# Cross-attention values: row sums folded into the 32-row remainder's weights, two 64-row products in two banks, and VectorE's first low-query block ahead of the normalisation

**Trace summary.** How to read it: one execution, slowest core, us unless ns; L and a number is a source line. 1 busy time by engine, 2 the same in 40 slices (tenths; PEclk the granted TensorE clock), 3 DMA queues, 4 the chain that set the end, 5 groups by cost and what they waited for, 6 DMA issues and landing times.

```text
span 2147.6 us, 25115 instructions
## 1 busy us (share of the span) xinstructions
PE 1886.0 (88%) x6814; PEld 920.4 (43%) x6815; DVE 1248.0 (58%) x2669; ACT 739.0 (34%) x1406; POOL 627.5 (29%) x588
## 2 busy tenths in 40 slices
PE   5699999899997669999997689999999996779997
PEld 3344444444442424444444344444444443534443
DVE  5656666765661689999987535444544234634433
ACT  3153344334333755555453232233222321311110
POOL 2043334324324116666666211011101001511111
PEclk8799999999998669999999889999999998589999
DMA  5100100100000893000001000000000004532220
GB/s 164 36 30 7 36 29 6 36 17 1 15 10 1 271 378 116 0 0 0 0 0 44 0 1 1 1 0 1 1 0 0 1 0 180 199 97 76 79 80 32
DMA packets 57211, 104.51 MB, mean 49 GB/s; under 512 B 14382, under 2 KB 18478, under 8 KB 55216
## 3 DMA queue, kind: packets, MB, share of 16 engines
q1 hardware_dynamic: 51456, 86.75, 12.3%
q0 software_dynamic: 5680, 16.85, 2.0%
HBM read 51.60 MB, written 53.82 MB: 49 GB/s over the span
## 4 chain that ended last, share of the span: by engine, by line
PE 64%; DVE 13%; issue 11%; POOL 6%; ACT 4%; DMA 0%; DVEq 0%; ACTq 0%; POOLq 0%; SPq 0%
PE bank L520 9%; PE bank L626 8%; PE bank L1512 6%; PE bank L1528 4%; DVE mtmp L829 3%; PE bank L1087 3%; PE bank L598 3%; PE bank L603 3%; PE bank L601 2%; PE bank L567 2%; PE bank L604 2%; PE bank L1105 2%; PE bank L1071 2%; PE bank L537 2%; PE bank L573 1%
## 5 line engine op out<-in xcount | busy, mean ns | idle before, releaser
L520 PE MATMUL bank<-xnT,wq 128*128 128x512 f32 x512 | 249.5, 622 | 4.3 <-ACT xnT L690 1.5
L338 POOL TENSOR_TENSOR probs<-probs,mk_a 128x512 f32<-128x512 f32 x128 | 162.7, 1298 | 266.3 <-ACT probs L712 266.2
L626 PE MATMUL bank<-wo,attnT 128*128 128x512 f32 x512 | 226.2, 595 | 0.0
L360 POOL TENSOR_TENSOR rcl<-rc,rch 128x256 fp32r<-128x256 f32 x32 | 23.3, 728 | 435.4 <-ACT rch L774 435.4
L520 PEld LDWEIGHTS bank<-xnT,wq 128*128 128x128 f32 x512 | 93.8, 195 | 120.8 <-issue 114.2
L626 PEld LDWEIGHTS bank<-wo,attnT 128*128 128x128 f32 x512 | 97.1, 192 | 110.9 <-issue 105.7
L1512 PE MATMUL bank<-w_in,mxT 128*128 x312 | 142.6, 600 | 2.2 <-DVE mxT L1578 2.2
L712 ACT ACTIVATE probs<-bank 128x512 f32<-128x512 f32 x160 | 88.3, 596 | 135.3 <-PE bank L573 100.4
L714 ACT ACTIVATE probs<-bank 128x512 f32<-128x512 f32 x160 | 87.7, 597 | 131.2 <-PE bank L573 104.1
L1245 DVE MATCH_REPLACE8 Wk<-m,Wk 128x512 f32<-128x512 f32 x192 | 128.4, 677 | 0.0
L534 PE MATMUL bank<-kh,qh 128*128 128x512 f32 x256 | 87.5, 453 | 45.3 <-DVE ql L805 26.8
(11 more groups left out here) (247 smaller groups left out, 3620.9 us busy)
## 6 DMA issues: line engine op xcount, KB each, us to landing
sorted_tokens<-pad_row SPq DMA_DIRECT2D x3, 8514.0 KB, 49.0
x_res<-sorted_tokens SPq DMA_DIRECT2D x39, 258.0 KB, 2.7
sorted_tokens<-pad_row SPq DMA_DIRECT2D x1, 8772.0 KB, 57.5
x_res<-in_x SPq DMA_DIRECT2D x8, 1024.0 KB, 5.6
w_in<-in_w_in SPq DMA_DIRECT2D x8, 1024.0 KB, 15.0
w_down<-in_w_down SPq DMA_DIRECT2D x8, 512.0 KB, 15.2
mk_t<-in_mask SPq DMA_DIRECT2D x8, 308.0 KB, 3.0
wk<-in_wk SPq DMA_DIRECT2D x2, 1024.0 KB, 8.3
```

Source lines behind the costliest of these rows:

```text
L338: pool.tensor_tensor(pr[:, u % 10, :], pr[:, u % 10, :], (mk_a if j < 4 else mk_b)[:], ALU.add)\
L520: mm = pe.matmul(qm(u)[:], wq[:, c, P * q:P * q + P], xnT[:, c, :], start=(c == 0), stop=(c == C - 1), skip_group_check=True)
L626: mm = pe.matmul(out_bank(t)[:], attnT[:, q, P * t:P * t + P], wo[:, q, :], start=(q == 0), stop=(q == QUADS - 1))
```

**Timings so far.**

| what | value |
| --- | --- |
| median of 3 runs | 2146.01 us (2145.92 to 2149.24) |
| the profiled execution's own time | 2149.79 us |
| its span, instructions | 2147.6 us, 25115 |
| busy over the span: PE, PEld, DVE, ACT, POOL | 88%, 43%, 58%, 34%, 29% |
| chain that ended last: PE, DVE, issue, POOL, ACT | 64%, 13%, 11%, 6%, 4% |
| layer 0 attention, 60 to 600 us: PE, DVE, ACT, POOL busy | 492.34, 343.88, 201.88, 188.95 us; clock 0.94 |
| layer 1 attention, 1250 to 1700 us: PE, DVE, ACT, POOL busy | 439.14, 197.23, 128.52, 43.45 us; clock 0.99 |
| clock in 140-180, 180-220, 220-260, 260-300 us | 0.96, 0.91, 1.00, 0.91 |

**Task.**

```python
x = x + L0_xattn(layernorm(x), ctx, mask, ...)     # this stage changes
x = x + L0_ffn(layernorm(x), ...)
x = x + L1_xattn(layernorm(x), ctx, ctx, ...)      # and this one, the same code
x = x + L1_ffn(layernorm(x), ...)

# both cross-attentions: x (2, 2048, 512), ctx (2, 154, 512), 16 heads of 32
logits = einsum('btnh,bfnh->bnft', k, q * 32 ** -0.5)  # + bias in layer 0
weights = softmax(logits, axis=-1)
attn = einsum('bnft,btnh->bfnh', weights, v)
out = einsum('bfnh,nhd->bfd', attn, wo)
```

**Change tried.** The weights of the remainder's values are block diagonal: in the rows of head j, 32 columns hold values and 96 hold zeros. The change writes the ones of the row sums into the free columns, 32*((j+2)%4) and on, of `vb` itself, and drops `one_b`. The remainder then takes one product of rows 0 to 63 into bank 6 and one of rows 64 to 127 into bank 7. So bank 6 holds the values of heads 0 and 1 in rows 0 to 63 and the sums of heads 0 and 1 in rows 64 to 127, and bank 7 the sums of heads 2 and 3 in rows 0 to 63 and their values in rows 64 to 127. ScalarE takes a quad's values out in two instructions of 64 rows. The sums, now in two banks, are copied into a tile `sums` (64 rows by ScalarE, ahead of its values, and 64 by VectorE) before the reciprocal, and `spread` takes its rows in the new order. In the body, VectorE does `low_queries(n, 0)` and `maxima(n, 0)` after `stats(nn)` and before `normalise(nn)`; before, they came after it.

```diff
@@ -147,6 +146,7 @@
         rc = lent.enter_context(nc.sbuf_tensor("rc", [P, GW], F32))
         rch = lent.enter_context(nc.sbuf_tensor("rch", [P, GW], F32R))
         rcl = lent.enter_context(nc.sbuf_tensor("rcl", [P, GW], F32R))
+        sums = lent.enter_context(nc.sbuf_tensor("sums", [P, GW], F32))
         lent.close()
         pr = work.enter_context(nc.sbuf_tensor("probs", [P, 10, GW], F32))
         attnT = work.enter_context(nc.sbuf_tensor("attnT", [P, GT, D], F32))
...
@@ -284,27 +284,28 @@
...
-            pool.affine_select(out=spread[:], in_=spread[:].bitcast(F32), compare_op=ALU.not_equal, fill=1.0, base=0,
-                               pattern=[[-1, QUADS], [-32, 4], [0, DH]], channel_multiplier=1)\
-                .then_inc(sem("selected"), 1)
+            for half in range(2):
+                w = spread[:, :, 2 * half:2 * half + 2, :]
+                pool.affine_select(out=w, in_=w.bitcast(F32), compare_op=ALU.not_equal, fill=1.0,
+                                   base=0 if half else -64, pattern=[[-1, QUADS], [-32, 2], [0, DH]],
+                                   channel_multiplier=1).then_inc(sem("selected"), 1)
             pool.affine_select(out=one_a[:], in_=one_a[:], compare_op=ALU.not_equal, fill=1.0, base=0,
...
@@ -429,15 +430,14 @@
...
-            dve.wait_ge(sem("zeroed"), layer * 7 + 7)
-            flat_b = one_b[:].rearrange("p q n -> p (q n)")
-            for j in range(4):
-                rows = slice(KB * j, KB * j + KB)
-                dve.memset(flat_b[rows, KB * j:KB * j + 3 * (P + 1) + 1:P + 1], 1.0).then_inc(sem("one_b"), 1)
-                dve.memset(one_b[rows, 0, KB * j + QUADS:KB * j + KB], 1.0).then_inc(sem("one_b"), 1)
-            dve.wait_ge(sem("one_b"), layer * 12 + 8)
-            for j in range(4):
-                dve.memset(one_b[KB * j:KB * j + DUP, :, :], 0.0).then_inc(sem("one_b"), 1)
+            dve.wait_ge(sem("zeroed"), layer * 6 + 6)
+            for b in range(B):
+                flat_b = vb[:, b, :, :].rearrange("p q n -> p (q n)")
+                for j in range(4):
+                    rows = slice(KB * j, KB * j + KB)
+                    col = KB * ((j + 2) % 4)
+                    dve.memset(flat_b[rows, col:col + 3 * (P + 1) + 1:P + 1], 1.0).then_inc(sem("one_b"), 1)
+                    dve.memset(vb[rows, b, 0, col + QUADS:col + KB], 1.0).then_inc(sem("one_b"), 1)
...
@@ -588,27 +588,32 @@
             def values(g, b, q):
                 G = layer * GROUPS + g
-                pe.wait_ge(sem("a_raw"), at(ATT, "a_raw", G, q + 1))
+                pe.wait_ge(sem("a_raw"), at(ATT, "a_raw", G, 2 * q + 2))
                 if q == 0:
                     pe.wait_ge(sem("a_at"), at(ATT, "a_at", G, 1))
                     pe.wait_ge(sem("o_free"), at(ATT, "o_free", G, 5))
                 pe.wait_ge(sem("p_done"), at(ATT, "p_done", G, 5 * q + 5))
                 slot = 5 * (q % 2)
-                for j in range(4):
-                    pe.matmul(bank[6][DH * j:DH * j + DH, :], va[:, b, P * q + DH * j:P * q + DH * j + DH],
-                              pr[:, slot + j, :], start=True, stop=False, skip_group_check=True)
-                for j in range(4):
-                    pe.matmul(bank[7][DH * j:DH * j + DH, :], one_a[:, q, :], pr[:, slot + j, :],
-                              start=(q == 0), stop=False, skip_group_check=True)
-                pe.matmul(bank[6][:], vb[:, b, q, :], pr[:, slot + 4, :], start=False, stop=True, skip_group_check=True)
-                pe.matmul(bank[7][:], one_b[:, q, :], pr[:, slot + 4, :], start=False, stop=(q == QUADS - 1),
-                          skip_group_check=True).then_inc(sem("pv_done"), 1)
+                for half in range(2):
+                    o = bank[6 + half]
+                    for j in (2 * half, 2 * half + 1):
+                        pe.matmul(o[DH * j:DH * j + DH, :], va[:, b, P * q + DH * j:P * q + DH * j + DH],
+                                  pr[:, slot + j, :], start=True, stop=False, skip_group_check=True)
+                    for j in (2 * half, 2 * half + 1):
+                        to = DH * ((j + 2) % 4)
+                        pe.matmul(o[to:to + DH, :], one_a[:, q, :], pr[:, slot + j, :], start=(q == 0), stop=False,
+                                  skip_group_check=True)
+                for half in range(2):
+                    rows = slice(64 * half, 64 * half + 64)
+                    mm = pe.matmul(bank[6 + half][:], vb[rows, b, q, :], pr[rows, slot + 4, :], start=False, stop=True,
+                                   skip_group_check=True)
+                mm.then_inc(sem("pv_done"), 1)
             def spread_sums(g):
                 G = layer * GROUPS + g
                 pe.wait_ge(sem("a_rl"), at(ATT, "a_rl", G, 2))
-                pe.wait_ge(sem("a_raw"), at(ATT, "a_raw", G, QUADS + 1))
+                pe.wait_ge(sem("a_raw"), at(ATT, "a_raw", G, 2 * QUADS + 2))
                 for q in range(QUADS):
                     o = bank[6 + q % 2]
                     if q >= 2:
@@ -723,7 +728,11 @@
             def take_values(g, q):
                 G = layer * GROUPS + g
                 act.wait_ge(sem("pv_done"), at(ATT, "pv_done", G, q + 3))
-                act.activation(attnT[:, q, :], bank[6][:], ACT.Copy).then_inc(sem("a_raw"), 1)
+                if q == QUADS - 1:
+                    act.activation(sums[0:64, :], bank[7][0:64, :], ACT.Copy).then_inc(sem("a_cs"), 1)
+                for half in range(2):
+                    rows = slice(64 * half, 64 * half + 64)
+                    act.activation(attnT[rows, q, :], bank[6 + half][rows, :], ACT.Copy).then_inc(sem("a_raw"), 1)
             def ahead(g, b):
                 feature_major(g, range(GT))
@@ -882,15 +891,21 @@
                     keep(g - 1)
                 if nn is not None:
                     stats(nn)
+                if more:
+                    low_queries(n, 0)
+                    maxima(n, 0)
+                if nn is not None:
                     normalise(nn)
                 if more:
-                    for q in range(3):
+                    for q in (1, 2):
                         low_queries(n, q)
                         maxima(n, q)
                 dve.wait_ge(sem("pv_done"), at(ATT, "pv_done", G, QUADS + 2))
+                dve.tensor_copy(sums[64:P, :], bank[6][64:P, :]).then_inc(sem("a_cs"), 1)
+                hold(dve, "a_cs", at(ATT, "a_cs", G, 2))
                 for half in range(2):
                     cols = slice(GW // 2 * half, GW // 2 * half + GW // 2)
-                    dve.reciprocal(rc[:, cols], bank[7][:, cols]).then_inc(sem("a_rc"), 1)
+                    dve.reciprocal(rc[:, cols], sums[:, cols]).then_inc(sem("a_rc"), 1)
                 if more:
                     low_queries(n, 3)
                     maxima(n, 3, (0,))
```

More of the change, by code:

```diff
@@ L53 @@
 ATT = dict(a_bn=4, a_mv=4, a_ve=1, a_rs=1, a_xn=4, a_tp=4, a_te=4, a_qh=4, qm_done=24, qm_free=24, a_red=20, a_mx=3,
-           a_mt=1, a_mh=1, sc_done=20, a_ev=20, a_sm=20, p_done=20, pv_done=4, a_raw=4, a_rc=2, a_rh=2, a_rl=2,
+           a_mt=1, a_mh=1, sc_done=20, a_ev=20, a_sm=20, p_done=20, pv_done=4, a_raw=8, a_cs=2, a_rc=2, a_rh=2, a_rl=2,
            spread=4, a_at=4, o_done=4, o_free=4, o_bn=4, o_mv=4)
@@ L128, in program @@
         one_a = sb("one_a", [P, QUADS, DH])
-        one_b = sb("one_b", [P, QUADS, P])
         spread = sb("spread", [P, QUADS, 4, DH], F32R)
@@ L160, in program @@
         kf = work.enter_context(nc.sbuf_tensor("kf", [P, 2, KEYS], F32))
-        work.enter_context(nc.sbuf_tensor("beyond", [P, 11534], F32))
+        work.enter_context(nc.sbuf_tensor("beyond", [P, 12046], F32))
         ctx_sb = work.enter_context(nc.sbuf_tensor("ctxT", [P, B, C, KEYS], F32))
@@ L286, in pool_att_setup @@
             pool.memset(kh[:].bitcast(F32), 0.0).then_inc(zeroed, 1)
-            pool.memset(one_b[:], 0.0).then_inc(zeroed, 1)
             pool.memset(one_a[:], 0.0).then_inc(zeroed, 1)
@@ L291, in pool_att_setup @@
             pool.memset(mx_rows[:], 0.0).then_inc(sem("selected"), 1)
-            pool.wait_ge(zeroed, layer * 7 + 7)
+            pool.wait_ge(zeroed, layer * 6 + 6)
             pool.affine_select(out=sel[:], in_=sel[:].bitcast(F32), compare_op=ALU.not_equal, fill=1.0, base=0,
                                pattern=[[-32, 4], [-1, QUADS]], channel_multiplier=1).then_inc(sem("selected"), 1)
-            pool.affine_select(out=spread[:], in_=spread[:].bitcast(F32), compare_op=ALU.not_equal, fill=1.0, base=0,
-                               pattern=[[-1, QUADS], [-32, 4], [0, DH]], channel_multiplier=1)\
-                .then_inc(sem("selected"), 1)
+            for half in range(2):
[3 more added lines that the diff above has]
+                                   channel_multiplier=1).then_inc(sem("selected"), 1)
             pool.affine_select(out=one_a[:], in_=one_a[:], compare_op=ALU.not_equal, fill=1.0, base=0,
```

(12 more changed lines are left out.)

**Estimate beforehand.** The prediction took TensorE to bound both attention stages and summed 2146 - 61 - 26 - 8 + 12 + 6 = 2069 us. It forecast 2070 us, range 2045 to 2108 us, with chance 0.93 of faster by over 0.2%.

**After the run.** Change in run time: -2.5%.

The changed kernel takes 2091.26 us (median, 2089.74 to 2091.72) against 2145.97 us; the ratio is 0.9748, with a 95% interval of 0.9734 to 0.9762. It is 55 us faster. The profiled execution's span is 2088.0 us against 2147.6 us. TensorE's busy time falls from 1886.0 to 1828.1 us, ScalarE's rises from 739.0 to 786.3 us, and VectorE's stays (1248.0, 1249.5 us).

A forecast was written before the change was run, and what follows sets the result against it.

The forecast's parts named there:

- TensorE bounds both stages: Both attention layers: TensorE is busy 492 of 540 us and 439 of 450 us, so work taken from it comes off the end.
- The overlap, 61 us in the sum: Remainder of 64 quads: two 64-row products run side by side, 0.96 us a quad instead of 1.92, saving 61 us.
- a half overlap: Remainder's 64-row products overlap only by half, each fp32 product being two instructions issued in order: about 2100 us.
- the way to a slower kernel: 64-row products do not overlap and longer waits at groups' ends cost 48 us of clock: 2186 us; slower had chance 0.04.
- The low queries, 26 us in the sum: VectorE's reordering removes nearly all of TensorE's 26.8 us of waits for the low queries, saving 26 us.
- The clock, 8 us in the sum: Layer 0's granted clock, 0.91 in every second stretch: fewer pauses for low queries give some back, estimated at 8 us.
- The copy of the sums, 12 us added: Ahead of the reciprocal, on the path to the last quad's high queries: 0.75 us for 16 groups adds 12 us.
- The values' two copies, 6 us added: Values leave in two copies of 0.6 us instead of one, between two close quads: about 6 us more.

**Why the prediction was right, and what its sum had wrong.**

The prediction said 2070 us, between 2045 and 2108; the kernel takes 2091 us. Of the 76 us that were forecast, 55 came. The main cause is the one it named. The two remainder products of 64 rows run side by side, and the waits for the first quad's low queries in layer 0 are gone. Each part was measured alone: the products brought 25 us (2145 to 2121 us), the reordering 30.5 us (to 2115 us).

**TensorE bounds both stages, so that what it saves comes off the end: true in layer 1, hardly in layer 0.** Once VectorE's order is changed, the products shorten layer 1's stretch by 20.0 us and layer 0's by 2.8 us, though they save TensorE the same work in both. In layer 0 VectorE's queue sets when TensorE may go on at each group's end; the part on the copy shows how.

**The overlap, 61 us in the sum: right in kind, too large.** The prediction took 1.92 us for the two full products of a quad and 0.96 us for the two halves. With the halves put back to 128 rows, nothing else altered, the kernel took 2132.4 us, so the side-by-side run is worth 41 us. What a pair costs depends on what follows it. Here are the pairs of another quad with the start of the next work, before and then after:

```profile
135.47 1.12 PE L603 MATMUL bank<-probs,vb 128*128 128x512 f32 x2
136.43 1.02 PE L604 MATMUL bank<-probs,one_b 128*128 128x512 f32 x2
137.38 0.50 PE L567 MATMUL bank<-qh,kh 32*128 32x512 f32 x2
```

```profile
130.49 1.13 PE L608 MATMUL bank<-probs,vb 64*128 64x512 f32 x4
131.55 0.50 PE L567 MATMUL bank<-qh,kh 32*128 32x512 f32 x2
```

In two quads of a group the pair of full products holds back the next work by 1.91 us, in the last by 1.82 us; in the third, where the next scores start before the pair is through, the scores behind them (L537) start 3.00 us after the pair before and 2.34 us after it now. The 64-row pair takes 1.06 us in all four. That saves 0.85, 0.85, 0.66 and 0.76 us, 0.78 us a quad on average. Over a whole group at full clock TensorE's busy time fell from 69.02 us (the reordering alone) to 66.06 us (the change), 2.96 us or 0.74 us a quad. 64 x 0.74 is 47 us. So the term was 14 us too large: the 64-row pair costs 0.1 us more than was put, and the full pair costs less than 1.92 us where other work can start early (the 3 us between 64 x 0.78 and 64 x 0.74 stay open). The feared case, a half overlap because a product of fp32 operands is two instructions, did not come: the four instructions of a 64-row pair take 1.13 us together, four with 128 rows 1.98 us. Nor did the way to a slower kernel: it put 2186 us for products that do not overlap, with 48 us of lost clock, and without the overlap the kernel took 2132.4 us, at a clock no lower than the change's. The Trainium skill, TensorEngine Tiling (Array Packing), Key Properties, says that different tiles of the array can load and multiply in parallel, and the trace agrees: 1.06 us for two products of 64 rows against 1.91 us for two of 128 rows, ahead of the same work. It says too that a change of the tiling mode drains the engine. The trace is in line with it, without proving it: the first pair of 32-row products behind work of other shape takes 0.33 to 0.35 us until the next pair, and the pairs behind it 0.23 us.

**The low queries, 26 us in the sum: right in kind, too large.** In the kernel before, VectorE waited for GpSimd ahead of the normalisation, then normalised, and only then made the low queries:

```profile
188.47 5.86 DVE L798 TENSOR_SCALAR xn<-x_res,mv,rs 128x512 f32 x4 [3.82 <-POOL rs L325]
194.25 0.74 DVE L805 SCALAR_TENSOR_TENSOR ql<-bank,zero,qh 128x512 fp32r<-128x512 f32 x1
```

TensorE waited 3.49 us for them, until 195.04 us. With the new order VectorE makes them as soon as the high queries are there. TensorE's waits for low queries fell from 26.8 to 10.8 us, 16 us. The prediction's total was read off the page without looking where it lies. One wait of 6.2 us is in layer 0's start, ahead of the first group, and another 3.3 us is in the start of layer 1; neither has a body in which the order could change, and both are still there.

**The clock, 8 us in the sum: the size right, by two larger terms that nearly cancel.** With the reordering alone, TensorE's busy time for the same work over six groups of layer 0 fell from 432.3 to 415.4 us, and the granted clock rose from 0.94 to 0.98 up to 0.98 to 1.00. In the changed kernel, the same six groups at full clock would be 6 x 66.06 = 396.4 us, and they take 406.3 us. So 17 us were given back, and 10 us were lost again. The loss goes with the longer waits at the groups' ends: over the six groups it was 1.3 us with waits of 0.8 to 0.9 us (the reordering alone), 2.6 and 4.0 us with waits of 1.4 to 1.6 us (the change with full products; the change with both copies of the sums on ScalarE), and 9.9 us with the change's 2.3 to 2.5 us.

**The copy of the sums, 12 us added: the size right by luck, the place wrong and a part of the cause missed.** The prediction put 0.75 us on all 16 groups. In layer 1 the wait for the last quad's high queries is 0.78 or 0.85 us before and after: nothing was added. In layer 0 it rose from 0.82 or 0.89 us to 2.33 or 2.49 us in seven groups, and that is the whole 10.9 us. TensorE waits here for ScalarE, and ScalarE for VectorE: in ScalarE's order the last quad's high queries stand behind the high part of the reciprocal's first half.

```python
                for half in range(2):
                    ...
                    act.wait_ge(sem("a_rc"), at(ATT, "a_rc", G, half + 1))
                    act.activation(rch[:, cols], rc[:, cols], ACT.Copy).then_inc(sem("a_rh"), 1)
                    if half == 0 and more:
                        high_queries(n, 3)
```

In a layer 0 group of the changed kernel VectorE goes from the last maximum to the copy and the reciprocal, and ScalarE's high queries follow at once on the high part, with TensorE's wait ending at 152.54 us:

```profile
148.00 0.69 DVE L840 TENSOR_REDUCE mxb<-mtmp 128x16 f32<-128x512 f32 x1
148.72 0.69 DVE L904 COPY sums<-bank 64x512 f32<-64x512 f32 x1
149.57 3.36 DVE L908 RECIPROCAL rc<-sums 128x256 f32<-128x256 f32 x2 [0.16 <-DVE sums L904]
...
151.36 0.42 ACT L783 ACTIVATE rch<-rc 128x256 fp32r<-128x256 f32 x1 [3.04 <-DVE rc L908]
151.80 0.69 ACT L702 ACTIVATE qh<-bank,zero 128x512 fp32r<-128x512 f32 x1
```

and in one of layer 1, where the high queries wait for TensorE's queries (L520) instead:

```profile
1461.37 0.68 DVE L842 TENSOR_REDUCE mxb<-bank 128x16 f32<-128x512 f32 x1
1463.34 0.69 DVE L904 COPY sums<-bank 64x512 f32<-64x512 f32 x1 [1.29 <-PE bank L608]
...
1465.97 0.42 ACT L783 ACTIVATE rch<-rc 128x256 fp32r<-128x256 f32 x1 [0.94 <-DVE rc L908]
1466.96 0.69 ACT L702 ACTIVATE qh<-bank,bq 128x512 fp32r<-128x512 f32 x1 [0.58 <-PE bank L520]
```

In layer 1 VectorE stands idle until the last product is done. In layer 0, where each of the third quad's maxima is two instructions because of the mask, it does not: its own queue decides when the reciprocal begins. That was so in the kernel before as well:

```profile
154.50 0.69 DVE L831 TENSOR_REDUCE mxb<-mtmp 128x16 f32<-128x512 f32 x1
155.10 3.36 DVE L893 RECIPROCAL rc<-bank 128x256 f32<-128x256 f32 x2
```

ScalarE had copied the last values out from 153.7 us on, so the sums were there by then. So in layer 0 whatever TensorE saves between the third quad's scores and the last quad's queries, it waits for, and the copy makes VectorE's queue longer on top. One stretch shows both, from the start of the third quad's last scores (L537) to the end of TensorE's wait. It is 8.69 us in the kernel before, and 9.79 us with the change, with 64-row products and with 128-row products alike; with both copies on ScalarE, and so none on VectorE, it is 8.81 us. So of the 1.51 us by which the wait grew in this group, 1.10 us are VectorE's longer path (from the last maximum to the reciprocal it is 1.57 us, start to start, where it was 0.60 us), and 0.41 us are work that TensorE saved and then waited for. Over the seven groups that is 7.7 us for the copy's path and 3.2 us of lost saving. Taking the last quad's high queries on ScalarE ahead of the reciprocal's high part would cut this chain; it was not tried.

**The values' two copies, 6 us added: too much.** TensorE's idle time ahead of the values' products, where it waits for the exponentials and for the copies, rose from 8.6 to 11.5 us (L598, now L600), and in the last groups the wait for GpSimd's low part of the reciprocal from 9.4 to 11.1 us: under 5 us together. All that the change adds can also be read at once: with full products the changed kernel took 17.5 us more than the reordering alone (2132.4 against 2114.9 us), where the prediction had 12 + 6 us.

**The sum with the measured terms** is 2146 - 47 - 16 - 7 + 11 + 5 = 2092 us, against 2091 us. (The clock's term here is 17 - 10.) That it closes to 1 us is partly luck. The terms were read from the profiled executions, which lie 59.6 us apart, and 5.6 us of these are in no term: TensorE's busy time fell by 57.9 us where the terms hold 54, and its idle time by 1.7 us where they hold none.

**What this means for the two parts together.** The stretches run from the first to the last output projection of a layer. Each is from one profiled execution, up to 4 us off its kernel's median:

| kernel | median, us | layer 0, us | layer 1, us |
| --- | --- | --- | --- |
| before | 2146.0 | 538.4 | 487.0 |
| products alone | 2120.8 | 533.3 | 467.0 |
| reordering alone | 2114.9 | 507.8 | 487.0 |
| both, the change | 2091.3 | 505.0 | 467.0 |
| both, 128 rows in each product | 2132.4 | 515.9 | 488.7 |
| both, no copy on VectorE | 2080.6 | 494.0 | 468.1 |

The products bring 20.0 us in layer 1 and only 2.8 us in layer 0 once the order is changed (507.8 to 505.0 us), though they save TensorE the same work, 2.96 us a group at full clock. In layer 0 the longer wait takes 1.5 to 1.6 us of it back in each group, and the lower clock most of the rest. With VectorE's copy moved to ScalarE, which stood idle there, layer 0's stretch falls by 11.0 us.

**What to carry to other kernels.**

A product that sits between two hand-overs is worth what the receiving engine leaves of it: look at what that engine does just before it takes the result, and if it comes there without idle time, the saving turns into a wait. Work added for such a saving (here a 0.7 us copy) belongs on the engine that is idle at that moment, not on the one whose queue sets the next start. And read a total of waits by where it lies: 9.4 of 27 us were in the two layers' starts, which the edit did not touch.

**What was not expected of the hardware.**

Removing a wait of 3.5 us a group gave back 3.3 us more, in TensorE's busy time for the same instructions (72.32 to 69.02 us), as the granted clock of the group went from 0.96 to 1.00. The reverse was seen where a wait grew. Behind waits of 2.3 to 2.5 us the 12 us that follow were granted 0.72 of full speed in two of these three groups of the changed kernel:

```profile
224.00:236.00 12.00, 11.24 (x32) 5.38 (x32) 10.58 (x19) 0.42 (x1) 0.73 (x1) 1.00 0.00 1
...
294.00:306.00 12.00, 11.50 (x27) 6.48 (x28) 9.59 (x15) 0.63 (x2) 1.03 (x2) 0.72 0.00 0
...
366.00:378.00 12.00, 11.72 (x28) 6.61 (x29) 9.55 (x16) 0.42 (x1) 0.72 (x1) 0.72 0.00 0
```

Taken over all seven groups of layer 0 that have this wait:

| kernel | wait at the group's end, us | groups of seven with less than full clock in the 16 us behind it |
| --- | --- | --- |
| reordering alone | 0.8 to 0.9 | 1 |
| before (and a wait of 2.3 or 3.5 us earlier in most groups) | 0.8 to 0.9 | 3 |
| both, 128 rows in each product | 1.5 to 1.6 | 2 |
| both, no copy on VectorE | 1.4 to 1.6 | 3 |
| both, the change | 2.3 to 2.5 | 6 |
| products alone (and a wait of 2.3 or 3.5 us earlier in most groups) | 2.3 to 2.5 | 7 |

The wait of 2.49 us at 224 us left the clock at full speed, and one of the same length at 294 us did not, and some groups lost clock behind waits of 0.8 to 0.9 us, so a wait's length alone does not decide it. What else does was not tested.
